# Warm-up transposes replaced by half-array products in an attention and gate kernel

## What was changed

The sixteen transposes of the identity, each 128 columns through the whole array, give way to twelve products in fp32. `warm_up(2, 4)` issues four products with 64 weight columns each (128 rows by 64 columns of the array), by turns for the lower and the upper half of the output partitions, which stream 512 columns: the identity, read four times through a broadcast. Then it issues eight with 64 rows (64 by 128), by turns for the lower and the upper half of the input partitions, which stream 128 columns each, into two PSUM banks by turns. The second bank, `ps_t[1]`, is written before its first use too. Nothing else in the kernel differs.

```diff
--- before.py
+++ after.py
@@ -617,11 +617,16 @@
                 mm = pe.transpose(ps_short[:, part * P:(part + 1) * P], qn[:, part * P:(part + 1) * P], ident[:, :])
             mm.then_inc(qn_t_ready, 1)
 
-        def warm_up(products):
+        def warm_up(columns, rows):
 
             pe.wait_ge(ident_ready, 2)
-            for _ in range(products):
-                pe.transpose(ps_t[0][:, 0:P], ident[:, :], ident[:, :])
+            wide = ident[:, :].unsqueeze(1).to_broadcast([P, BANK // P, P])
+            for _ in range(columns):
+                for half in (slice(0, QT), slice(QT, P)):
+                    pe.matmul(ps_t[0][half, :], ident[:, half], wide, start=True, stop=True)
+            for _ in range(rows):
+                for i, half in enumerate((slice(0, QT), slice(QT, P))):
+                    pe.matmul(ps_t[i][:, 0:P], ident[half, :], ident[half, :], start=True, stop=True)
 
         def own_transposes():
             pe.wait_ge(own_n_ready, 1)
@@ -650,7 +655,7 @@
             for head in range(NH - LAST_Y, NH):
                 output_product(head, last_y[half], half_columns(half))
 
-        warm_up(16); row_transposes(0); key_weight_transposes(); row_transposes(1); row_transposes(2); key_product(0)
+        warm_up(2, 4); row_transposes(0); key_weight_transposes(); row_transposes(1); row_transposes(2); key_product(0)
         key_product(1); row_transposes(3); key_product(2); own_transposes(); key_product(3); own_products(); query_weights(0)
         query_latent_transposes(); query_weights(1); queries(0); query_weights(2); queries(1); key_transposes(0)
         query_transposes(0); queries(2); key_product(4); query_transposes(1); query_weights(3); key_product(5); scores(0)
```

## What the kernel has to compute

```python
xn = layernorm(x)                                   # x: 1024 x 512, fp32
q  = rms_norm(xn @ wq_a.T, q_norm_w) @ wq_b.T       # 32 heads of 128 + 64 (rope)
kv = xn @ wkv_a.T                                   # 64 latent + 64 rope columns
kv_up = rms_norm(kv[:, :64], kv_norm_w) @ wkv_b.T   # keys and values of 32 heads
probs = softmax(causal((q_nope @ k_nope.T + q_pe @ k_pe.T) * scale))
s  = (probs @ v) @ wo.T
g  = silu(xn @ dequantised(W_q, scales, zeros, scale2, mask).T + bias)
out = x + s * g
```

## Where the time went without the edit

| | before |
|---|---|
| time, median of 3 runs | 151.77 us (150.65 to 151.91) |
| span of the profiled execution, slowest core | 148.7 us |
| spans of the eight cores | 147.3 to 148.7 us |
| TensorE busy | 140.0 us, 94% of the span |
| VectorE, ScalarE, GpSimd busy | 78%, 66%, 55% |
| mean granted clock, die 0 and die 1 | 1.000 and 0.993 |

### One profiled run, no edit

One profiled execution on the slowest core, in us unless ns is written; L12 is line 12 of the kernel. 1 busy time (PEld: TensorE's weight loads), 2 busy tenths in 40 slices (PEclk: granted clock), 3 DMA queues, 4 the chain that ended last, 5 costly groups with the idle time before them and its releaser, 6 DMA issues.

```text
span 148.7 us, 3462 instructions; the slowest of 8 cores (147.3 to 148.7 us)
## 1 busy us (share of the span) xinstructions
PE 140.0 (94%) x1222; PEld 120.6 (81%) x1222; DVE 115.5 (78%) x285; ACT 97.5 (66%) x246; POOL 82.5 (55%) x85
## 2 busy tenths in 40 slices
PE   5869979999799999999999999999999999999991
PEld 5669968898689898988998889887888877677791
DVE  0472299899897989889988896778696699579852
ACT  3151666659999999996987575667574467547200
POOL 4000395382628600899930079565886969679930
PEclk9977999999999999999999999999999999999999
DMA  4899989998999980000009702615534605480002
GB/s 135 199 335 337 288 256 308 342 303 283 317 315 326 321 203 17 2 4 0 7 0 291 280 0 71 247 40 192 231 106 181 258 29 201 157 282 0 4 0 71
DMA packets 6385, 25.78 MB, mean 173 GB/s; under 512 B 736, under 2 KB 1248, under 8 KB 4832
## 3 DMA queue, kind: packets, MB, share of 16 engines
q1 hardware_dynamic: 6368, 25.56, 53.3%
HBM read 25.30 MB, written 0.26 MB: 172 GB/s over the span
## 4 chain that ended last, share of the span: by engine, by line
PE 84%; DMA 4%; ACT 4%; DVE 3%; issue 2%; SPq 1%
PE ps_t L562 10%; PE ps_y L452 5%; PE ps_gap L501 5%; PE ps_long L452 5%; PE ps_long L598 4%; DMA wv<-x 4%; PE ps_long L454 4%; PE ps_y L454 4%; PE ps_long L453 4%; PE ps_y L453 4%; PE ps_pv L582 3%; PE ps_pv L586 3%; PE ps_pv L583 3%; PE ps_pv L516 3%; PE ps_gap L509 2%; PE ps_short L452 2%
## 5 line engine op out<-in xcount | busy, mean ns | idle before, releaser
L1126 POOL TENSOR_TENSOR wo_lo<-wo_raw,wo_hi 128x512 fp32r<-128x512 f32 x11 | 15.1, 1383 | 12.3 <-DVE wo_hi L926 12.3
L900 DVE TENSOR_TENSOR pt_lo_long<-ps_t,pt_hi_long 128x512 f16<-128x512 f32 (+3 forms) x32 | 17.3, 583 | 5.5 <-ACT pt_hi_long L754 5.4
L1106 POOL TENSOR_TENSOR b_lo<-pack,b_hi 128x256 fp32r<-128x256 f32 x8 | 6.2, 773 | 20.8 <-ACT b_hi L717 20.4
L885 DVE CUSTOM_DVE_ANT_0 sm_long<-ps_long,causal 128x1024 f32<-128x1024 f32 (+3 forms) x16 | 16.2, 1015 | 1.6 <-PE ps_long L454 1.0
L743 ACT ACTIVATE p_long<-sm_long,row_min 128x1024 f32<-128x1024 f32 (+3 forms) x16 | 16.0, 997 | 1.5 <-DVE row_min L885 1.5
L754 ACT CAST pt_hi_long<-ps_t 128x512 f16<-128x512 f32 (+3 forms) x32 | 14.5, 507 | 2.7 <-PE ps_t L562 2.7
L762 ACT ACTIVATE o_row<-ps_pv,row_rcp 128x64 f32<-128x64 f32 x32 | 10.2, 320 | 8.7 <-PE ps_pv L586 7.4
L562 PE MATMUL ps_t<-ident,p_long 128*128 128x128 f32 x104 | 14.4, 275 | 0.0
L452 PE MATMUL ps_long<-k_hi,q_hi 128*128 128x512 f32 (+2 forms) x32 | 12.5, 391 | 0.0
L562 PEld LDWEIGHTS ps_t<-ident,p_long 128*128 128x128 f32 x104 | 11.7, 141 | 0.6 <-DVE pt_lo_short L900 0.2
L454 PE MATMUL ps_long<-k_hi,q_lo 128*128 128x512 f32 (+2 forms) x32 | 11.3, 352 | 0.0
(11 more groups left out here) (274 smaller groups left out, 462.0 us busy)
## 6 DMA issues: line engine op xcount, KB each, us to landing
wo_raw<-wo_t SPq DMA_DIRECT2D x8, 1024.0 KB, 6.4
pack<-q_pack SPq DMA_DIRECT2D x8, 768.0 KB, 10.2
wv<-x SPq DMA_DIRECT2D x4, 256.0 KB, 6.3
wo_raw<-x SPq DMA_DIRECT2D x4, 256.0 KB, 7.0
x_t<-x_cols SPq DMA_DIRECT2D x4, 256.0 KB, 8.9
wo_raw<-w_scale SPq DMA_DIRECT2D x1, 1024.0 KB, 8.0
wo_raw<-w_zero SPq DMA_DIRECT2D x1, 1024.0 KB, 11.0
x_t<-w_int SPq DMA_DIRECT2D x1, 1024.0 KB, 10.6
```

Source lines behind the costliest of these rows:

```text
L885: dve.tensor_tensor_reduce(masked[:, 0:width], ps[:, start:start + width], causal[:, S - width:S], -SCALE, -MASKED, ALU.add, ALU.min, row_ ...
L900: dve.tensor_tensor(lo[:, cols], ps_t[k % 2][:, 0:width], hi[:, cols], ALU.subtract).then_inc(pt_done, 1)
L1126: pool.tensor_tensor(w_lo, w, f32(w_hi), ALU.subtract).then_inc(wo_done, 1)
```

## A guess before measuring

Arriving data was taken to set what follows the warm-up. The direct term on the slowest core was about 0 and the clock loss stayed; the expected -0.1 us gave 151.7 us, range 150.5 to 153.0.

## Measured

The edit saved 0.65% of the run time.

The changed kernel took 150.36 us (median of 16 executions, 149.96 to 151.11) against 151.38 us (150.50 to 152.23, also 16) in the same series: a ratio of 0.9935, 95% interval 0.9912 to 0.9959. In a second series on another occasion the same pair gave 0.9979 (0.9961 to 0.9998). The change makes the kernel faster, by 0.2% to 0.65%. Executions in which cores of a die ran at about 0.83 of the clock for all or part of the time are left out of every count here.

What follows compares the result with a forecast made beforehand.

Steps and rivals of the forecast that it cites:

- the gap lies behind the warm-up and stays: Core 5, after the warm-up: the gap in TensorE's work remains, and with it the 1.3 us lost in the key products.
- its other case: Warm-up halves running one after another: they cost 5.5 us and end near 7.0 us at the latest.
- the halves overlap: Expected case for the warm-up: 1,536 columns at 1.79 ns, 2.75 us, ending near 4.3 us, 0.9 us earlier than before.
- delay of the key weights: Key-weight transposes, if halves run one after another: at most 1.1 us later on core 0, nothing on core 5.
- 0.4 of an early delay: From early TensorE work to the kernel's end: about 0.4 of any early delay was said to reach the end.
- The slower rival: All cores at half clock to about 14 us, roughly 4 us of work doubled: 153.8 us; slower by over 1%: 0.13.

## Afterwards

### Why the prediction was wrong

**The main cause of the measured gain.** In the kernel before, TensorE has little to do between about 6 and 9 us, while x is still arriving, and on a quarter of the cores (63 of 256) its granted clock then falls, to 0.50 for some 3.5 us on the two cores of its profile that fell, just when the key products begin (on core 5 these take 3.27 us instead of 1.95 us). Such a core's span is 0.8 us longer (148.42 against 147.65 us, 148.48 against 147.63 us), and in 22 of 32 executions it alone was the slowest of the eight, which sets the time (in 3 more it tied). The new warm-up lasts until 6 to 7 us and leaves less of that stretch: 3 of 200 cores fell, and in 3 of 25 executions such a core was the slowest. The old transposes, 24 instead of 16, did the same: 2 of 120 cores fell, and the kernel took 0.9976 and 0.9956 of the time before in two series, against 0.9979 for the change beside the second. Eight transposes put into the stretch itself, behind the old warm-up, also brought the falls down to 3 of 80. Half-array products alone, no longer than the old warm-up, left them at 6 of 48, clearly more than 3 of 200 and not clearly fewer than 63 of 256.

The falls are also large enough. The slowest core of the kernel before took 148.59 and 148.71 us on average in its two later series. With 0.8 us taken off every core that fell, it would have been 148.18 and 148.21 us (an estimate): 0.4 and 0.5 us less. The changed kernel, run beside the second of these series, was at 148.32 us, 0.4 us less than before.

Work in the stretch goes with the clock in the eight profiles too. Three of their 64 cores fell; they had been busy for 1.35 to 1.52 us between 6 and 9 us. Seven others with 1.40 to 1.47 us kept their clock, and of the 54 with more work none fell.

**What was foreseen, and the step that failed.** The forecast named the right place: the clock that falls behind a gap in TensorE's work on the slowest core, and 1.3 us lost in its key products. It then held that "the gap lies behind the warm-up and stays". That is the failed step. The transposes behind the warm-up are not tied to their old times, so a warm-up that ends 1 to 2 us later pushes them into the gap: on core 5 TensorE was busy for 2.75 us from 6 to 9 us instead of 1.37 us. The forecast was 151.7 us, 0.1 us less than before, with a low end of 150.5 us; measured were 150.36 against 151.38 us. A change of less than 1% was rightly called the likeliest. It also reckoned with the clocks of one execution, while the falls come and go from one execution to the next.

**The length of the warm-up was mis-sized.** The forecast put it at 1,536 columns, 2.75 us, ending near 4.3 us: it counted one instruction for a product, as for a transpose. But each fp32 product is two matrix instructions (in the profile after, four products show as x8, eight as x16), so 6,144 columns are streamed, 3,072 with the halves side by side; at 1.79 ns a column that is 5.5 us, and the warm-up does end between 6.0 and 7.2 us, the earlier end where the clock rises on the way. The Trainium skill, "FP8 and Floating Point Precision", section "TensorE Precision Notes", says that true fp32 makes four passes through the array. The trace agrees: a product's two instructions take 0.112 us each for 128 columns at 2.4 GHz (on core 0 before, sixteen from 8.16 us to 9.95 us), about two cycles a column each and four together. The trace before had it too: eight key products of tiles 0 and 1 stand there as x16. The right length alone would not have saved the forecast: its other case, with the halves one after another, had 5.5 us and an end near 7.0 us, and let the gap stay there too.

**That the halves overlap was right.** The profile after (first line) shows eight instructions of 512 columns in the time that a kernel with half as many products, all in the same half of the array, needs for four (second line):

```profile
L626 PE MATMUL ps_t<-ident x8: 1061/1061/1116, 1.5 to 4.1; 128*64 128x512 f32 x8
```

```profile
L626 PE MATMUL ps_t<-ident x4: 1061/1061/1114, 1.5 to 4.1; 128*64 128x512 f32 x4
```

These are lines of a query for one source line on core 5: least, median and longest duration in ns, then the first and last start in us. In both the first instruction starts at 1.5 us and the last at 4.1 us. The Trainium skill, "TensorEngine Tiling (Array Packing)", section "Key Properties", says that different tiles can load weights and multiply in parallel, and these rows bear it out.

**The later end of the warm-up cost nothing that can be seen.** The forecast allowed a delay of the key weights of up to 1.1 us and booked it at about 0. In the comparison on one chip, with the warm-up 1 to 2 us longer, cores without a fall took 147.58 us, against 147.63 us before. In the profile after, the key products wait for the last x tile anyway on every core (0.25 us on core 5, 1.75 us on core 4). That part of the reasoning held.

**How much of a delay reaches the end.** The forecast let 0.4 of an early delay reach the end. On the profiled core 5 a fall costs TensorE 3.27 - 1.95 = 1.32 us in the key products and 1.01 - 0.66 = 0.35 us in the transposes before them, 1.67 us together, and the span grows by 0.77 to 0.85 us: about a half. The share was sized nearly right; the loss was never booked as something that the change could win back.

**The slower rival did not come.** The forecast's way to a slower kernel was that half-filled tiles keep all cores at 1.2 GHz until 14 us. No profiled core of the changed kernel stayed there beyond about 7.3 us. A slow start does occur: with the four products of 64 weight columns alone one core of eight stayed there until about 11 us, and with all products in one half of the array one of eight did until about 10 us. The second of these kernels had no gain (0.9994, interval 0.9974 to 1.0013); whether slow starts are the reason is not shown.

**What stays open.** In the first series the change gave 0.9935, in the later one 0.9979. The changed kernel was more nearly alike in both (150.36 and 150.06 us, medians) than the kernel before (151.38 and 150.42 us). Falls of 0.8 us account for the 0.4 us of the later series; at the same rate they would give about half of the 1.0 us of the first. There the clocks of the kernel before are known for one execution only, with two of eight cores down and a slowest span of 148.7 us. With the 1.8 us by which the time usually exceeds that span, the median of 151.38 us means a slowest span near 149.6 us (an estimate), 0.9 us more. A heavier loss does occur: in one later execution a core with a mean clock of 0.977 took 150.1 us, and the kernel 151.88 us. Whether that was common in the first series can't be told.

### What to carry to other kernels

A warm-up has two ends. Besides what it does for the clock at the start, ask how thin TensorE's work is in the stretch that follows and whether a longer warm-up, or a few dummy products inside that stretch, would bridge it; the time it takes from a stretch of waiting cost nothing that could be measured here (cores without a fall: 147.58 us, against 147.63 us before). And look at the clock of every core in many executions: the time is that of the slowest of eight, so a fall on one core in four decided most executions. For the falls the length of the warm-up mattered more than the kind of dummy product: with the new products 3 of 200 cores fell, with 24 transposes 2 of 120. And count instructions and not calls: an fp32 product is two instructions, a transpose one.

### What the runs showed of the hardware

- A fall is a matter of chance at a given thin stretch. In one execution of the kernel whose warm-up had only the four products of 64 weight columns, cores 1 and 5 waited 1.13 and 1.23 us for the last x tile after an equal warm-up. Core 5's clock went to 0.50 and core 1's stayed at 1.00. The length of a single wait doesn't decide it: core 4 of the changed kernel waited 1.75 us and kept its clock. The Trainium skill, "TensorE: Matmul & The Clock Gate", section "HAM oscillation — how this bites in real kernels", describes waits for DMA of about 3 to 5 us that bring the clock down between bursts. Core 5 agrees in that its clock fell behind waits for data, but the longest of them was 1.23 us.
- The granted clock of the windows does not show the slow start. It stands at 1.00 while the first transposes take 0.23 us each, twice the 0.11 us of later ones. On core 4 of the kernel with all warm-up products in one half of the array it reads so up to 10 us, with a mean of 1.000, though its instructions ran at half speed. Durations have to be read beside it:

```profile
7.00:8.00 1.00, 1.00 (x5) 1.00 1.00 318
8.00:9.00 1.00, 1.00 (x7) 1.00 1.08 330
9.00:10.00 1.00, 1.00 (x7) 1.00 0.98 306
10.00:11.00 1.00, 1.00 (x11) 1.00 1.10 280
```

- That half-array products bring the clock up later than transposes is not shown. In the profiled execution of the changed kernel, four of the eight cores ran nearly all of the 64-row products at the low level (1.86 to 2.08 us for the sixteen, against 1.16 us at the high one), to about 7 us. With 24 transposes, three of eight cores ran all of them at the low level, to 6.9 us, and a part of the four transposes of x behind them as well (0.82 to 0.94 us instead of 0.60 us).
